# A four-layer graph network in float32: whole row sums on VectorE in the first layer; in the attention layer exponentials that stay in PSUM, and small work and row masks on GpSimd

## The chip, the cores and the metric

One Trainium2 chip, one of its cores. The metric is the device time of one execution in microseconds (us); less is better. The kernel before takes 2944.01 us, the median of 3 runs (2941.85 to 2944.47).

## What is computed

`x` is 4096x128, `adj` a dense 4096x4096 float32 matrix without negative entries. Four layers follow each other; after each, `x = layernorm(x + layer(x))`. Only the first two matter here.

```python
# layer 0
h = x @ W.T + b
A = adj + eye
r = A.sum(axis=1) ** -0.5
out = (r[:, None] * A * r[None, :]) @ h
# layer 1, for each of 3 heads (adj with its diagonal cleared, called a)
hW = x @ W_head
e_plus = leaky_relu(concat([(a > 0) @ hW, (a < 0) @ hW]) @ v)
att = softmax(where(a > 0, e_plus[None, :], -9e15), axis=1)
support += (att * a) @ hW
# then two GRU cells on the supports
```

Layer 2 is a cosine attention over all pairs, layer 3 two products with `adj`. Neither is touched.

## The kernel before, in words

All of it is written by engine: each layer has one program for each engine, and semaphores order them. A tile is 128 rows of `adj` or `x`; there are 32. A block is the 128x4096 transposed slice of `adj` that belongs to a tile (2 MB), read over SyncE's queue (SP).

**Layer 0** (L185 to L495). For each block k, VectorE (DVE) folds its four quarters of 1024 columns into `acc` with three additions (`partial`, L430 to L432) and from k = 8 on once more to 512 columns (L435). TensorE (PE) sums over the partitions by multiplying the 8 or 4 tiles of 128 columns that are left with a column of ones (`sum_of`, L315). VectorE adds 1 and takes the reciprocal (`inverse_sum`, L444 to L447), ScalarE (ACT) looks for negative entries and takes the root (`negative_and_root`, L387, L391), GpSimd (POOL) refines the root in small steps (L288 to L296), ScalarE scales tile k of `g` (L396), and TensorE adds the products of tile k to all rows that are there (`product`, L308). Ahead of that, TensorE makes `h` in eight groups of four tiles: a product with W (L347), and one of the identity with the bias (L348); ScalarE copies each group to `g` (L407).

**Attention** (L965 to L1300). The loop goes over the tiles t, and in a tile over Q = 12 chunks q: 3 heads times 4 chunks of 1024 columns of the block. Chunk q goes through three engines:

- TensorE `exponents` (L1205): 8 bfloat16 products into two PSUM banks. Chunks alternate between banks 0, 1 and 2, 3.
- ScalarE (L1278): exponential, from PSUM to `expd` in SBUF, one of 3 buffers.
- VectorE `weigh` (L1107): `min(expd, 1) * block` to `wgt` in SBUF, one of 3 buffers.
- TensorE `weighted_sum` (L1217): 8 float32 products with `hW`, summed in bank 4 or 5.

TensorE runs `exponents` two chunks ahead of `weighted_sum`; before exponents of q + 2 it waits until the exponential of q has left the banks.

Beside this pipeline runs the preparation of later tiles. The rows of tile t + 3 arrive over SP's queue, and ScalarE turns them into masks (`row_mask`, L1255, two halves of 2048). VectorE sets the diagonal (L1047) and for tile t + 2 adds masks and scores and takes the minimum (`row_piece`, L1060, one of 6 after each second `weigh`, two SBUF inputs of 2048 columns). ScalarE takes the exponentials of these pieces and sums them (`row_sum`, L1266). From the minima VectorE builds `mcol` for tile t + 1 in eight small steps (`beyond` L1090, `max_step` L1080, L1082), TensorE transposes it (`turn_max`, L1228), ScalarE copies it to `mrow` (L1271). VectorE inverts the sums (`inverse_step`, L1116, L1121, L1124) and, after the tile, scales and adds the three heads' sums (`combine_step`, L1135, L1138); SP stores them (L1019). GpSimd does nothing in this loop.

The order on each engine is written out by hand: the bodies say after which chunk each small step stands.

```python
for q in range(Q):                      # VectorE, cut
    if q % 2 == 1 and left >= 2: row_ready(t + 2, q // 2)
    weigh(t, u, q)
    if q % 2 == 1 and left >= 2: row_piece(t + 2, u, q // 2)
for q in range(Q):                      # TensorE, cut
    exponents(t, u, q + 2)
    weighted_sum(t, u, q)
```

## Time and profile before

| What | Value |
|---|---|
| Median of 3 runs | 2944.01 us |
| Profiled execution, its own time | 2940.49 us |
| Its span, first to last instruction | 2938.7 us |
| Busy: TensorE, its weight loads, VectorE, ScalarE, GpSimd | 88%, 86%, 55%, 48%, 4% |
| Mean granted TensorE clock, as a share of full speed | 0.957 |
| Layer 0 | about 0 to 345 us |
| Attention loop, first to last `weigh` | 817 to 1832 us |
| HBM read | 506.5 MB |

The shares are means over layers with different limits: VectorE is nearly idle in the last 500 us and busiest in the attention loop. The time of the profiled execution lies 1.8 us above its span, and 3.5 us below the median.

### The profile page before, as it was taken

Reading aid. Unit: us, or ns where it says so; the run is one execution under the profiler, and the core shown is the slowest. Engines: PE = TensorE matmul, PEld = TensorE weight load, DVE = VectorE, ACT = ScalarE, POOL = GpSimd, SP = SyncE. Lnnn points to the kernel's source line nnn. Section 1 sums busy time; section 2 is a strip of 40 time slices with the busy share of each in tenths; the row PEclk is TensorE's granted clock in tenths of the full one; section 3 lists DMA queues with packets and bytes.
Section 4 is the critical chain, followed back from the end, with each engine's and each line's share of the span. In section 5 each row is a group of like instructions: output and inputs, shape, how many; then the busy total and the mean of one; then the engine's idle time right before and its main releaser. Section 6 shows DMA issues by size and latency. Waiting matters only on the chain. (4 is left out here: it accounts for less than half of the span.)

```text
span 2938.7 us, 58469 instructions
## 1 busy us (share of the span) xinstructions
PE 2590.6 (88%) x24077; PEld 2523.6 (86%) x24077; DVE 1624.8 (55%) x2654; ACT 1422.2 (48%) x1639; POOL 123.4 (4%) x268
## 2 busy tenths in 40 slices
PE   6999899995288898889889889659999997999997
PEld 6899889994278888888888889559999996999997
DVE  3773323325789999999999996663333333000001
ACT  5662120002588888888888885255555552000000
POOL 2561000000000000000000000000000000000000
PEclk8999899997699999999999999879999998999999
DMA  9685447743324223323422320233333315877874
GB/s 373 226 321 215 171 180 259 260 164 139 132 95 167 116 117 150 139 117 125 164 116 117 150 112 32 99 145 144 143 143 143 143 58 220 295 289 291 298 294 171
DMA packets 54059, 516.56 MB, mean 176 GB/s; under 512 B 6048, under 2 KB 15808, under 8 KB 23744
## 3 DMA queue, kind: packets, MB, share of 16 engines
q1 hardware_dynamic: 53616, 514.91, 46.3%
q8 instruction: 76, 1.25, 0.2%
q14 instruction: 31, 0.25, 0.0%
q10 hardware_dynamic: 336, 0.15, 0.0%
HBM read 506.50 MB, written 8.54 MB: 175 GB/s over the span
## 5 line engine op out<-in xcount | busy, mean ns | idle before, releaser
L1217 PE MATMUL banks<-hW,wgt 128*128 128x128 f32 x6144 | 780.5, 280 | 99.2 <-DVE wgt L1107 98.9
L1217 PEld LDWEIGHTS banks<-hW,wgt 128*128 128x128 f32 x6144 | 716.8, 192 | 125.4 <-DVE wgt L1107 107.8
L1107 DVE SCALAR_TENSOR_TENSOR wgt<-expd,at 128x1024 f32<-128x1024 f32 x384 | 465.3, 1219 | 74.9 <-ACT expd L1278 56.3
L1060 DVE CUSTOM_DVE_ANT_0 score<-row,ebc 128x2048 f32<-128x2048 f32 x192 | 438.3, 2284 | 7.4 <-ACT score L1266 7.3
L1278 ACT ACTIVATE expd<-banks 128x1024 f32<-128x1024 f32 x384 | 389.6, 1037 | 59.7 <-PE banks L1205 42.1
L1266 ACT ACTIVATE score<-score,stats 128x2048 f32<-128x2048 f32 x192 | 386.8, 2015 | 2.5 <-DVE stats L1067 2.5
L1630 DVE TENSOR_TENSOR wgt<-expd,blk 128x1024 f32<-128x1024 f32 x128 | 156.7, 1225 | 294.4 <-ACT expd L1611 294.4
L1578 PE MATMUL banks<-x_ones,wgt 128*128 128x129 f32 x2048 | 257.9, 278 | 3.3 <-DVE wgt L1630 3.3
L1205 PE MATMUL banks<-mrow,prow 128*128 128x128 bf16 x3072 | 235.4, 220 | 21.5 <-ACT expd L1278 19.1
L1567 PE MATMUL banks<-xhT 128*128 (+1 forms) x2048 | 249.2, 275 | 0.9 <-PEq L1493 0.9
L1731 PE MATMUL banks<-x,blk 128*128 128x128 f32 x2048 | 231.8, 277 | 15.1 <-PEq L1642 15.1
L1731 PEld LDWEIGHTS banks<-x,blk 128*128 128x128 f32 x2048 | 231.6, 194 | 15.3 <-issue 15.3
L1578 PEld LDWEIGHTS banks<-x_ones,wgt 128*128 128x128 f32 x2048 | 238.4, 191 | 6.5 <-DVE wgt L1630 3.7
L1598 ACT ACTIVATE tnh<-banks,bscale 128x1024 f32<-128x1024 f32 x128 | 142.5, 1114 | 201.8 <-PE banks L1567 201.7
L1567 PEld LDWEIGHTS banks<-xhT 128*128 128x128 f32 x2048 | 238.5, 192 | 1.1 <-issue 1.1
L144 ACT ACTIVATE col<-col 128x32 f32<-128x32 f32 x4 | 0.9, 229 | 490.1 <-DVE col L114 490.1
L1731 PE MATMUL banks<-xhT,blk 128*128 128x128 f32 x2048 | 229.0, 275 | 0.6 <-DVE xhT L1752 0.6
L1731 PEld LDWEIGHTS banks<-xhT,blk 128*128 128x128 f32 x2048 | 228.8, 192 | 0.8 <-DVE xhT L1752 0.8
L1205 PEld LDWEIGHTS banks<-mrow,prow 128*128 128x128 bf16 x3072 | 204.2, 99 | 26.2 <-ACT expd L1278 19.3
L778 PE MATMUL banks<-x,ebc 128*128 128x128 f32 x1536 | 177.5, 276 | 2.5 <-DVE ebc L109 1.9
L778 PEld LDWEIGHTS banks<-x,ebc 128*128 128x128 f32 x1536 | 173.3, 192 | 3.7 <-issue 3.7
L1611 ACT ACTIVATE expd<-tnh 128x1024 f32<-128x1024 f32 x128 | 133.9, 1047 | 0.0
(264 smaller groups left out, 2523.5 us busy)
## 6 DMA issues: line engine op xcount, KB each, us to landing
blk<-in_adjT_blk_dram SPq DMA_DIRECT2D x64, 2048.0 KB, 7.7
row<-in_adj_dram SPq DMA_DIRECT2D x32, 2048.0 KB, 10.4
at<-in_adjT_blk_dram SPq DMA_DIRECT2D x32, 2048.0 KB, 7.8
blk<-in_adj_cols_dram SPq DMA_DIRECT2D x32, 2048.0 KB, 7.8
ebc<-in_adjT_blk_dram SPq DMA_DIRECT2D x27, 2048.0 KB, 7.8
at_block<-in_adjT_blk_dram SPq DMA_DIRECT2D x18, 2048.0 KB, 7.9
ring_last<-in_adjT_blk_dram SPq DMA_DIRECT2D x8, 2048.0 KB, 7.8
row<-in_adjT_blk_dram SPq DMA_DIRECT2D x7, 2048.0 KB, 9.3
```

What stands on the lines that cost most here:

```text
L778: last = nc.tensor.matmul(ps[:, u % 2, 0:D], ring[u][:, j * P:(j + 1) * P], x[:, j * P:(j + 1) * P], start=(j == 0), stop=(j == NT - 1))
L1060: nc.vector.tensor_tensor_reduce(score[:, slot * RCH:(slot + 1) * RCH], row_of(u, half), ebc[:, h * N + half * RCH:h * N + (half + 1) * RC ...
L1107: nc.vector.scalar_tensor_tensor(out=wgt[q % WGT][:, :], in0=expd[q % EXPD][:, :], scalar=1.0, in1=blk[u][:, c * CH:(c + 1) * CH], op0=ALU ...
L1205: last = nc.tensor.matmul(ps[:, 2 * (q % 2) + k // 4, (k % 4) * P:(k % 4 + 1) * P], prow[:, j * P:(j + 1) * P], mrow[u][:, h * P:(h + 1) * P],
L1217: last = nc.tensor.matmul(ps[:, 4 + u, h * D:(h + 1) * D], wgt[q % WGT][:, k * P:(k + 1) * P], hW[:, (j * HEADS + h) * D:(j * HEADS + h + ...
L1266: nc.scalar.activation(piece, piece, ACT.Exp, scale=-1.0, bias=nmax[u][:, h:h + 1], accum_out=den[u][:, k:k + 1]).then_inc(s_den, 1)
L1278: nc.scalar.activation(expd[q % EXPD][:, :], ps[:, 2 * (q % 2):2 * (q % 2) + 2, :] .rearrange("p a c -> p (a c)"), ACT.Exp).then_inc(s_r, 1)
L1567: last = nc.tensor.matmul(ps[:, 2 * (q % 2) + k // 4, (k % 4) * P:(k % 4 + 1) * P], xhT[:, j * P:(j + 1) * P], xhT[:, bass.ts(t, P)], star ...
L1578: last = nc.tensor.matmul(ps[:, 4 + u % 2, 0:XW], wgt[q % 2][:, k * P:(k + 1) * P], x1s[:, j * XW:(j + 1) * XW], start=(j == 0), stop=(j = ...
L1598: nc.scalar.activation(tnh[q % 2][:, :], ps[:, 2 * (q % 2):2 * (q % 2) + 2, :] .rearrange("p a c -> p (a c)"), ACT.Tanh, scale=bs[:, 0:1]) ...
L1630: nc.vector.tensor_tensor(wgt[q % 2][:, :], expd[q % 2][:, :], blk[u][:, q * CH:(q + 1) * CH], ALU.mult).then_inc(s_b, 1)
L1731: last = nc.tensor.matmul(ps[:, u % 2, 0:D], ring[u][:, j * P:(j + 1) * P], operand[:, j * P:(j + 1) * P], start=(j == 0), stop=(j == NT - 1))
```

## The change

Layer 0: `partial` goes on to fold (1024, 512, 256 columns) until 128 are left, so `sum_of` is one product; the bias product is gone, and VectorE adds the bias while it copies `h` from PSUM to `g` (four groups after block 1, four after block 2), which ScalarE did before.

Attention: ScalarE writes the exponential back into the PSUM banks that it read, `weigh` reads it there, and the chunks use three pairs of banks (0 to 5) in turn; TensorE runs three chunks ahead and waits for `weigh` of the chunk that had the banks. `wgt` has 4 buffers. Bank 6 or 7 takes the weighted sums and the transposed `mcol`. The row masks (now four pieces of 1024, each waiting for the `row_piece` of the tile before of the same number), the eight steps of `mcol`, two of the three steps of the inverse and the adding of heads stand on GpSimd; the scaling of heads stands on ScalarE (`scale_sum`). On VectorE, `invert` (the reciprocal) is left.

```diff
-                        n = summed_tiles(k)
-                        for i in range(n):
-                            last = nc.tensor.matmul(ps[:, LAST_BANK, SUM_AT + k:SUM_AT + k + 1],
-                                                    acc[:, i * P:(i + 1) * P], ones[:, :],
-                                                    start=(i == 0), stop=(i == n - 1))
-                        last.then_inc(s_sum, 1)
+                        nc.tensor.matmul(ps[:, LAST_BANK, SUM_AT + k:SUM_AT + k + 1], acc[:, 0:P], ones[:, :], start=True,
+                                         stop=True).then_inc(s_sum, 1)
...
-                            nc.tensor.matmul(where, xT[:, t * P:(t + 1) * P], w[:, :], start=True, stop=False)
-                            last = nc.tensor.matmul(where, ident[:, :], b[:, :], start=False, stop=True)
+                            last = nc.tensor.matmul(where, xT[:, t * P:(t + 1) * P], w[:, :], start=True, stop=True)
...
-                        if summed_tiles(k) == 4:
-                            link(last)
-                            last = nc.vector.tensor_tensor(acc[:, 0:QUARTER // 2], acc[:, 0:QUARTER // 2], acc[:, QUARTER // 2:],
-                                                           ALU.add)
+                        for width in (4 * P, 2 * P):
+                            link(nc.vector.tensor_tensor(acc[:, 0:width], acc[:, 0:width], acc[:, width:2 * width],
+                                                         ALU.add))
+                        last = nc.vector.tensor_tensor(acc[:, 0:P], acc[:, 0:P], acc[:, P:2 * P], ALU.add)
...
+                        for q in range(4 * k - 4, 4 * k) if k in (1, 2) else ():
+                            dve.wait_ge(s_h, q + 1)
+                            nc.vector.tensor_tensor(
+                                g[:, q * 512:(q + 1) * 512].rearrange("p (k c) -> p k c", c=D),
+                                ps[:, 2 + q % 2, :].rearrange("p (k c) -> p k c", c=D),
+                                b[:, :].rearrange("p (a c) -> p a c", a=1).broadcast_to([P, 4, D]),
+                                ALU.add).then_inc(s_hev, 1)
...
-            SLOTS, EXPD, WGT = 3, 3, 3
+            SLOTS, BANKS, WGT = 3, 3, 4
+            MASKS = 4
+            MCH = N // MASKS
...
-                                nc.vector.scalar_tensor_tensor(out=wgt[q % WGT][:, :], in0=expd[q % EXPD][:, :],
+                                nc.vector.scalar_tensor_tensor(out=wgt[q % WGT][:, :], in0=ps[:, 2 * (q % BANKS):2 * (q % BANKS) + 2, :]
+                                                               .rearrange("p a c -> p (a c)"),
...
-                                wait_from(pe, s_r, t * Q + q - 1)
+                                wait_from(pe, s_b, t * Q + q + 1 - BANKS)
...
-                                    if q == 3 and left:
-                                        turn_max(t + 1)
+                                    if q == 6 and left:
+                                        turn_max(t + 1, 1 - u)
...
-                                    nc.scalar.activation(expd[q % EXPD][:, :], ps[:, 2 * (q % 2):2 * (q % 2) + 2, :]
-                                                         .rearrange("p a c -> p (a c)"), ACT.Exp).then_inc(s_r, 1)
+                                    nc.scalar.activation(at, at, ACT.Exp).then_inc(s_r, 1)
...
-                                    if q == 4 and left:
+                                    if q in (2, 4, 6) and later:
+                                        scale_sum(t - 1, 1 - u, q // 2 - 1)
+                                    if q == 8 and left:
                                         max_row(t + 1, 1 - u)
-                                    if q in (8, 10) and left >= 3:
-                                        row_mask(t + 3, 1 - u, q // 2 - 4)
...
+                            def row_mask(t, u, m):
+
+                                if m == 0:
+                                    pool.wait_ge(s_row[u], (t - u) * 8 + 16)
+                                piece = row[:, u * N + m * MCH:u * N + (m + 1) * MCH]
+                                nc.gpsimd.tensor_scalar(piece, piece, 0.0, None, ALU.is_equal).then_inc(s_mask, 1)
...
+                            def body(t, u, left):
+                                if left:
+                                    shift_rows(t + 1, 1 - u)
+                                if not (isinstance(t, int) and t == 0):
+                                    add_heads(t - 1)
+                                for m in range(MASKS):
+                                    if left >= 3:
+                                        pool.wait_ge(s_top, (t + 2) * PIECES + m + 1)
+                                        row_mask(t + 3, 1 - u, m)
+                                    if left and m == 1:
+                                        for n in range(2):
+                                            sum_step(t + 1, 1 - u, n)
```

`shift_rows` holds the three `beyond` and five `max_step`, with the same operands as before; `add_heads` two 128x128 additions; `sum_step` an addition and a `max`, `mult` on 128x3.

How the instructions move, at two places. First VectorE, tile 1 of the attention, chunks 4 to 7 (`at` is the block, `score` the row pieces, `col` the heads' sums). Before:

```order
L1107 SCALAR_TENSOR_TENSOR wgt<-expd,at 128x1024
L109 SCALAR_TENSOR_TENSOR at<-ident,at 128x128
L1135 TENSOR_SCALAR col<-banks,stats 128x128
L1107 SCALAR_TENSOR_TENSOR wgt<-expd,at 128x1024
L1060 ISA score,stats<-row,ebc 128x2048
L1060 ISA stats 128x1
L1138 SCALAR_TENSOR_TENSOR col<-banks,stats,col 128x128
L1107 SCALAR_TENSOR_TENSOR wgt<-expd,at 128x1024
L1138 SCALAR_TENSOR_TENSOR col<-banks,stats,col 128x128
L1107 SCALAR_TENSOR_TENSOR wgt<-expd,at 128x1024
```

Changed:

```order
L1081 SCALAR_TENSOR_TENSOR wgt<-banks,at 128x1024
L109 SCALAR_TENSOR_TENSOR at<-ident,at 128x128
L1081 SCALAR_TENSOR_TENSOR wgt<-banks,at 128x1024
L1057 ISA score,stats<-row,ebc 128x2048
L1057 ISA stats 128x1
L1081 SCALAR_TENSOR_TENSOR wgt<-banks,at 128x1024 x2
```

The three instructions of `combine_step` are gone from between the chunks, and `weigh` reads `banks` (PSUM) in place of `expd`.

Second GpSimd, one tile of the changed attention loop (`es_sum` is the sum over heads); before, there is no row there.

```order
L1260 TENSOR_SCALAR mcol<-stats 128x36 x3
L1250 CAST mcol<-stats 128x3
L1252 TENSOR_TENSOR stats<-stats,mcol 128x3
L1250 CAST mcol<-stats 128x3
L1252 TENSOR_TENSOR stats<-stats,mcol 128x3
L1250 CAST mcol<-stats 128x3
L1278 TENSOR_TENSOR es_sum<-es_sum,col 128x128
L1280 TENSOR_TENSOR es_sum<-es_sum,col 128x128
L1238 TENSOR_SCALAR row<-row 128x1024 x2
L1269 TENSOR_TENSOR stats<-stats 128x3
L1273 TENSOR_SCALAR stats<-stats 128x3
L1238 TENSOR_SCALAR row<-row 128x1024 x2
```

These 16 instructions a tile are new on GpSimd: 12 small ones and 4 masks.

## Rows read from the trace of the kernel before

**Rows 1.** One line's instructions, one a tile: duration ns, first and last start.

```profile
L1271 ACT COPY mrow<-banks x32: 454/478/480, 795.3 to 1789.9; 128x384 bf16<-128x384 bf16 x32
```

**Rows 2.** Stretches: length, busy time of PE, PEld, DVE, ACT, POOL; clock, DMA, GB/s.

```profile
100.00:240.00 140.00, 131.90 (x1114) 130.60 (x1115) 98.66 (x146) 92.26 (x126) 81.74 (x147) 0.95 0.80 298
240.00:340.00 100.00, 99.76 (x894) 99.53 (x893) 30.44 (x141) 15.91 (x37) 2.95 (x12) 1.00 0.54 199
1182.00:1506.00 324.00, 290.01 (x2942) 279.95 (x2940) 304.55 (x434) 272.89 (x273) 0.00 (x0) 1.00 0.33 131
1799.00:1829.00 30.00, 30.00 (x318) 29.84 (x317) 17.07 (x18) 13.31 (x13) 0.00 (x0) 1.00 0.01 3
```

**Rows 3.** Groups by line, the page: busy us, mean ns, idle before and its releaser.

```profile
L1107 DVE SCALAR_TENSOR_TENSOR wgt<-expd,at 128x1024 f32<-128x1024 f32 x384 | 465.3, 1219 | 74.9 <-ACT expd L1278 56.3
L1060 DVE CUSTOM_DVE_ANT_0 score<-row,ebc 128x2048 f32<-128x2048 f32 x192 | 438.3, 2284 | 7.4 <-ACT score L1266 7.3
```

**Rows 4.** Timeline, TensorE in the last tile: start us, us.

```profile
1799.12 0.61 PE L1205 MATMUL banks<-mrow,prow 128*128 128x128 bf16 x8
1801.41 0.61 PE L1205 MATMUL banks<-mrow,prow 128*128 128x128 bf16 x8
```

**Rows 5.** Groups by line, 500 to 1800 us: ScalarE's masks, TensorE's transposes.

```profile
L1255 ACT ACTIVATE row<-row 128x2048 f32<-128x2048 f32 x64 | 123.6, 1936 | 13.9 <-DMA row<-in_adj_dram 7.5 <-PEq L922 6.4
L1228 PE MATMUL banks<-identb,mcol 128*128 128x128 bf16 x96 | 10.7, 221 | 37.0 <-DVE mcol L1080 37.0
```

**Rows 6.** Timeline in layer 0: ScalarE's scaling of g, tiles 10, 11 and 27, 28.

```profile
107.05 0.40 ACT L396 ACTIVATE ns<-ns,rinv 128x128 f32<-128x128 f32 x1 [1.64 <-POOL rinv L296]
113.10 0.40 ACT L396 ACTIVATE ns<-ns,rinv 128x128 f32<-128x128 f32 x1 [1.63 <-POOL rinv L296]
...
217.59 0.40 ACT L396 ACTIVATE ns<-ns,rinv 128x128 f32<-128x128 f32 x1 [2.73 <-POOL rinv L296]
224.53 0.40 ACT L396 ACTIVATE ns<-ns,rinv 128x128 f32<-128x128 f32 x1 [2.52 <-POOL rinv L296]
```

**Rows 7.** Groups by line, 500 to 1800 us: VectorE's small steps in attention.

```profile
L1138 DVE SCALAR_TENSOR_TENSOR col<-banks,stats,col 128x128 f32<-128x128 f32 x60 | 20.7, 345 | 0.0
L1090 DVE TENSOR_SCALAR mcol<-levels,stats 128x36 bf16<-128x36 f32 x96 | 17.0, 236 | 0.1
L1080 DVE CAST mcol<-stats 128x3 bf16<-128x3 f32 x96 | 16.2, 169 | 2.2
L1135 DVE TENSOR_SCALAR col<-banks,stats 128x128 f32<-128x128 f32 x30 | 10.3, 344 | 0.0
L1082 DVE TENSOR_TENSOR stats<-stats,mcol 128x3 f32<-128x3 f32 x64 | 10.1, 158 | 0.2
```

**Rows 8.** Groups by line, the page's view: a VectorE addition with one input in PSUM.

```profile
L576 DVE TENSOR_TENSOR edge_pre<-banks,edge_bias 128x1024 f32<-128x1024 f32 x16 | 19.0, 1217 | 10.1 <-PE banks L537 10.1
```

**Rows 9.** Groups by line, GpSimd: two small instructions and a wide one.

```profile
L289 POOL TENSOR_SCALAR root<-root 128x1 f32<-128x1 f32 x32 | 35.4, 1106 | 2.6
L294 POOL TENSOR_SCALAR root<-root 128x1 f32<-128x1 f32 x32 | 6.1, 191 | 2.8
L281 POOL TENSOR_SCALAR_AFFINE_SELECT ident<-ident 128x128 f32<-128x128 f32 x1 | 0.3, 292 | 0.2 <-POOL identb L278 0.2
```

**Rows 10.** Timeline in layer 0: GpSimd's step beside VectorE's addition.

```profile
114.99 1.23 DVE L431 TENSOR_TENSOR prow<-prow,at_block 128x1024 f32<-128x1024 f32 x1
115.13 1.17 POOL L289 TENSOR_SCALAR root<-root 128x1 f32<-128x1 f32 x1
```

**Rows 11.** DMA issues, the page: KB each, us from issue to landing.

```profile
row<-in_adj_dram SPq DMA_DIRECT2D x32, 2048.0 KB, 10.4
```

**Rows 12.** Groups by line, 0 to 380 us: sums, bias products and the third fold.

```profile
L315 PE MATMUL banks<-ones,prow 128*128 128x1 f32 x320 | 44.2, 263 | 30.5 <-DVE prow L432 22.9 <-DVE prow L435 7.7
L348 PE MATMUL banks<-b,ident 128*128 128x128 f32 x64 | 13.8, 302 | 0.0
L435 DVE TENSOR_TENSOR prow<-prow 128x512 f32<-128x512 f32 x24 | 16.6, 692 | 0.8
```

More of the change, by code:

```diff
@@ L969, in build @@
                 score = sb("score", [P, SLOTS * RCH], c=cl)
-                expd = [sb(f"expd{i}", [P, CH], c=cl) for i in range(EXPD)]
                 wgt = [sb(f"wgt{i}", [P, CH], c=cl) for i in range(WGT)]
@@ L974, in build @@
                 Q = HEADS * NCH
-                es = [col[:, i * D:(i + 1) * D] for i in range(2)]
+                es = sb("es_sum", [P, D], c=cl)
+                es_parts = [col[:, 0:D], col[:, D:2 * D], es[:, :]]
                 den = [stats[:, i * PIECES:(i + 1) * PIECES] for i in range(2)]
@@ L987, in build @@
                     "part_steps", "mcol", "mcol_T", "mrow", "exponent", "expd", "weighted", "summed")]
-                s_e, s_es = sem("gat_es_steps"), sem("gat_es")
-                s_eout = [sem(f"gat_es_out{i}") for i in range(2)]
+                s_ec, s_e, s_es, s_eout = [sem(f"gat_es_{k}") for k in ("scaled", "steps", "summed", "out")]
                 s_dz, s_rz, s_inv = sem("gat_diag_cleared"), sem("gat_row_diag_masked"), sem("gat_inverse_steps")
@@ L1036, in _ @@
                                 store(NT - 2 + u, u)
-                            for u in range(2):
-                                sp.wait_ge(s_eout[u], 16 * NT // 2)
+                            sp.wait_ge(s_eout, 16 * NT)
                     @block.vector
@@ L1154, in _ @@
                                     row_piece(t, t, k)
-                                for h in range(HEADS):
-                                    beyond(t, t, h)
-                                for n in range(5):
-                                    max_step(t, t, n)
                                 if t == 0:
@@ L1162, in body @@
                             def body(t, u, left):
-                                later = not (isinstance(t, int) and t == 0)
-                                split = left and later
                                 for q in range(Q):
@@ L1181, in body @@
                                         clear_diagonal(t + 1, 1 - u, (t + 1 - (1 - u)) * 8 + 16)
-                                    if 4 <= q < 4 + HEADS and later:
-                                        combine_step(t - 1, 1 - u, q - 4)
-                                    if 1 <= q < 4 and not later:
-                                        inverse_step(0, 0, q - 1)
-                                    if 7 <= q < 10 and left:
-                                        inverse_step(t + 1, 1 - u, q - 7)
-                                if not left:
-                                    for h in range(HEADS):
-                                        combine_step(t, u, h)
+                                    if q == 0 and isinstance(t, int) and t == 0:
+                                        invert(0, 0)
+                                    if q == 10 and left:
+                                        invert(t + 1, 1 - u)
                             blocks(dve, body)
@@ L1294, in _ @@
                             max_row(0, 0)
-                            for half in range(HALVES):
-                                row_mask(2, 0, half)
                             for k in range(PIECES):
```

176 lines of the change are left out of this document (90 added, 86 removed).

## Prediction

> **What bounds the kernel now.** I read the table of stretches first, then the groups by line, then the timeline of a few microseconds in each place that the change touches. The attention loop goes over 32 tiles, and one ScalarE copy stands in each: from its first to its last start there are 994.6 us and 31 intervals, so a tile takes 32.08 us [rows 1]. That is a third of the kernel, and nearly all of the change is in it. A stretch of 324 us in the loop's middle holds 10.1 such tiles [rows 2]. A tile of it has VectorE busy for 304.55 / 10.1 = 30.2 us, TensorE for 28.7, ScalarE for 27.0, GpSimd for 0. So VectorE is the bound, with 1.9 us idle in a tile, and behind it come two engines with little room. What makes VectorE wait is mostly the exponential (56.3 us in all, 1.8 a tile [rows 3]): with two pairs of banks, ScalarE can't be far ahead.
>
> How fast TensorE could go shows in the last tile, where VectorE has no row pieces left: TensorE is busy for 30.00 of 30 us at full clock [rows 2], and its groups of exponents start 2.29 us apart [rows 4]. Twelve chunks are 27.5 us; the transposes add 10.7 / 32 = 0.33 [rows 5]. No tile can be shorter than 27.8 us.
>
> In layer 0 two things alternate. Between tiles 10 and 11 the scalings of `g` are 6.05 us apart, and ScalarE waits 1.63 us for GpSimd in each [rows 6]: a loop from ScalarE over GpSimd back to ScalarE, which the change leaves alone. Between tiles 27 and 28 they are 6.94 us apart [rows 6], and TensorE is the bound: 94% busy from 100 to 240 us, 99.8% from 240 to 340 [rows 2]. Whatever TensorE is spared before 240 us while it is the bound arrives whole at the layer's end.
>
> **Attention, VectorE.** Removed, for each tile: three `beyond` 17.0 / 32 = 0.53 us, three casts 0.51, two subtractions 0.32, the scaling 10.3 / 30 = 0.34, two multiply-adds 20.7 / 30 = 0.69, and one reduction and one step on 128x3, 0.16 each as the subtractions [rows 7]. Together 2.7 us. What stays is 30.2 - 2.7 = 27.5 us.
>
> `weigh` now reads one input from PSUM. The nearest row is the bias addition of the GRU, also 128x1024 float32 with one input in PSUM: 1217 ns [rows 8], where `weigh` from SBUF takes 1219 [rows 3]. I add nothing.
>
> **Attention, ScalarE.** It loses two masks of 1.94 us [rows 5] and gets three scalings of 128x128; the nearest row is the scaling of `g`, 0.40 us [rows 6]. 27.0 - 3.9 + 1.2 = 24.3 us. An exponential that goes back to PSUM has no row; it would have to be 0.3 us longer than to SBUF (12 x 0.3 = 3.6) before ScalarE came up to the others. I take it as equal.
>
> **Attention, the waits.** Three pairs of banks and four `wgt` buffers let `exponents` of q + 3 start once `weigh` of q has let go of the banks. From there the loop back to VectorE is 0.6 us on TensorE and one exponential, and VectorE needs it only three chunks (7 us) later, so the 1.9 us of idle time should mostly go. New waits come in its place: ScalarE's first scaling stands behind the last weighted sum of the tile before, its copy of `mrow` behind transposes that TensorE now issues at chunk 6 and not 3, and GpSimd's adding of heads behind ScalarE's third scaling. Behind each of them stand exponentials or masks, but each has several us of slack. I leave 0.6 us of idle time in a tile.
>
> **Attention, GpSimd.** Here the trace of before has no row: the loop doesn't use the engine. What it has comes from layer 0. A GpSimd step on 128x1 takes 191 ns when VectorE is quiet, and the step with the same shape that stands beside VectorE's additions takes 1106 [rows 9]. In the timeline it starts 0.14 us after an addition with two SBUF inputs and ends 0.08 us after it (116.30 and 116.22 us) [rows 10]: it doesn't run slowly, it is held until the addition is over. That is the price of this change, since both engines now work side by side. The Trainium skill, page "SBUF — State Buffer", section "Who interferes with whom", has the rule for it: a VectorE instruction with two SBUF inputs and a GpSimd instruction that reads SBUF exclude each other for their whole length, and one with at most one SBUF input is free of this. By that rule, the trace agrees for the first half; no row here shows the second.
>
> I take it that the hold works both ways (nothing on GpSimd before is long enough to show it on VectorE): a mask and a `row_piece` (two SBUF inputs, 2.28 us, six a tile [rows 3]) exclude each other, and whoever comes second waits. Between two pieces there are two `weigh`, 2.44 us, in which GpSimd is free if PSUM operands don't lock it out. The masks come in pairs, since `sum_step` stands between the second and the third, and since the row of tile t + 3 is requested at the tile's start, takes 10.4 us [rows 11], and lands when the first two are already allowed. A pair costs VectorE what of it sticks out of 2.44 us.
>
> How long is a mask of 128x1024? The only wide instruction that reads is `affine_select`, 128x128 in 292 ns [rows 9]. Against the 191 ns of one column this is 0.8 ns a column, and 1024 columns take 1.0 us; if I spread all 292 ns over its 128 columns, they take 2.3 us. These are my bounds. I take 1.5 us, the middle in ratio, since neither way of spreading is right. The page "GPSIMD Engine Reference" of the Trainium skill, section "Elementwise — side-by-side cycle accounting", gives about 1.8 cycles an element at 1.2 GHz for a good loop (an estimate of 1.54 us here) and 1.03 where the port is the limit (0.88 us). With 0.88 us the pair would fit, and the sum would be that of the first rival.
>
> At 1.5 us a pair sticks out by 2 x 1.5 - 2.44 = 0.56, twice a tile 1.1 us. At 1.0 it is nothing, at 2.3 it is 4.3. The twelve small steps (0.2 to 0.3 us each) fit beside the chunks. GpSimd's own work, some 9 us a tile, is far below the period.
>
> The period: 27.5 + 1.1 + 0.6 = 29.2 us on VectorE, against 27.8 on TensorE and 24.3 on ScalarE. For 29 intervals that is 846.8 us; the last two, without pieces and masks, go at TensorE's 27.8, 55.6. Together 902 for the 994.6 of before: **93 us less**.
>
> The loop's beginning: the masks of tiles 0 and 1 go from ScalarE to GpSimd, 4 x 1.5 = 6.0 against 3.9 us for the first, which VectorE waits for; in exchange ScalarE doesn't hold its sums behind the masks of tile 2. I count 0, with 5 us to both sides.
>
> **Layer 0.** On TensorE, 320 records of sums in 44.2 us become 64, and 64 records of bias products (13.8 us) go [rows 12]. On VectorE three folds come for k < 8, two for later k: 0.69 for 512 columns [rows 12], some 0.4 and 0.3 for 256 and 128, so 1.4 and 0.7 us a block; and eight copies of `h` of 512 columns, 0.7 each.
> Before the loop, `h` and sums 1 and 2: TensorE is spared 13.8 + 28 x 0.138 = 17.7 us, VectorE gets 2 x 1.4 + 8 x 0.7 = 8.4, in series with it. I count half of the net 9.3, 5 us, since VectorE also waits for the second block's arrival there.
> For k up to about 15 the ScalarE-GpSimd loop is the bound: 0. From there to k = 31, TensorE is the bound in about half of the tiles, and is spared 6 x 0.138 = 0.8 us in each: 6 us. Together **11 us less**. Bounds: nothing (the folds take the place of the products), and 25 us (TensorE bound in all tiles from 8 on, and the whole of the net at the start).
>
> **The sum.** 93 + 11 = 104. From the profiled execution's 2940.5 us that gives 2836.5; the median lies 3.5 us above it, so the forecast for the median is **2840 us**, 3.5% below 2944. Its own range is 2815 to 2865 (a mask of 1.0 to 1.8 us, layer 0 from nothing to 25).
>
> **The rivals.**
> *TensorE is the bound at once* (0.15). If the mask takes 1.0 us or less, the lock costs nothing, and a tile falls to 27.9. For it: the slope of `affine_select` [rows 9], and TensorE's even pace when it isn't held up [rows 4]. Against it: two engines with 27.5 and 27.8 us of work would have to mesh without a gap. 29 x 27.9 + 55.6 = 865, 130 less, with layer 0 141: 2803 us.
> *The gain is lost in the order of waits* (0.19). ScalarE and GpSimd have one queue each. If ScalarE stands before the last weighted sum or the transposes, the next exponentials are late, and VectorE idles as before (1.9 us); with a lock of 1.1 the period is 30.5. For it: the wait for exponentials is the largest that VectorE has now [rows 3]. 29 x 30.5 + 55.6 = 940, 54 less, with layer 0 65: 2879 us.
> *GpSimd's work comes on top of VectorE's* (0.06). If the lock also holds against `weigh`, each GpSimd instruction takes its time out of VectorE's, which never rests: 4 x 1.5 for the masks, and some 3 us for the twelve small steps. The period is 27.5 + 9 + 0.6 = 37.1, and 29 x (37.1 - 32.08) = 146 us more, less 4 at the end and 11 in layer 0: 3075 us. It decides from the point at which GpSimd takes over 4.6 us a tile from VectorE (32.08 - 27.5 = 4.6, with no idle time left): then this change is slower. For it: all GpSimd steps of before beside an addition are held [rows 9, 10]. Against it: these additions all have two SBUF inputs.
>
> **Chances and range.** 0.60 for the forecast, 0.15, 0.19 and 0.06 for the rivals. The first three are faster. Within 0.2% (6 us, about what a measurement of this kernel tells from no change) lies only a narrow band between the second and third rival: 0.01. Faster 0.93, slower 0.06. The range goes from 2800, which takes in the first rival, to 2895, which takes in the second with a layer 0 that gives nothing.
>
> **What would show it.** Right: a tile of 28.5 to 29.8 us, VectorE over 95% busy in the loop's middle, masks on GpSimd of about 1.5 us when free, some `row_piece` or gaps before them longer by up to 1 us, `weigh` still at 1.22 us, TensorE's share over 93%. In layer 0 the scaling of tile 28 comes some 8 us earlier than at 224.5 us. Wrong: `weigh` or the exponential longer from PSUM; masks over 2.3 us; VectorE waiting for ScalarE behind its scalings; `row_piece` at 3 us and more.

## The result, and the profile after

The change makes the kernel faster: 2878.31 us, the median of 4 runs (2876.45 to 2880.06), against 2942.93 (2938.41 to 2944.47) in the same comparison. The ratio is 0.9783, with a 95% interval of 0.9766 to 0.98: 65 us less, where 104 were forecast. The time lies in the range of 2800 to 2895 us, but outside the forecast's own range of 2815 to 2865.

Where the time went shows in three landmarks, each the start of an instruction in both profiles, and in the span:

| Landmark | Before, us | After, us | Gained in the part |
|---|---|---|---|
| attention, VectorE's first memset | 770.42 | 761.21 | 9.2 (layer 0) |
| first `weigh` | 816.8 | 815.5 | -7.9 (the loop's beginning) |
| first product of the node GRU, after the loop | 1851.64 | 1785.11 | 65.2 (the loop) |
| span | 2938.7 | 2875.1 | -2.9 (the rest) |

Forecast were 11, 0 and 93 us for the first three. The stretches of [rows 2] of the profile after (length, busy time of PE, PEld, DVE, ACT, POOL; clock):

```profile
100.00:240.00 140.00, 124.54 (x1042) 121.83 (x1041) 114.01 (x189) 95.43 (x131) 80.48 (x149) 0.96 0.78 292
240.00:340.00 100.00, 95.23 (x852) 94.82 (x850) 35.09 (x168) 13.65 (x38) 0.96 (x5) 0.99 0.54 199
1182.00:1506.00 324.00, 308.02 (x3161) 297.67 (x3158) 305.29 (x325) 264.60 (x300) 234.19 (x168) 1.00 0.35 136
```

The same stretch of 324 us now holds 10.8 tiles of 30.02 us. A tile has VectorE busy for 28.3 us, TensorE for 28.5, ScalarE for 24.5 (24.3 was the forecast) and GpSimd for 21.7, where "some 9" was written. VectorE is at 94%, not over 95% as the forecast wanted: both heavy engines have 1.5 to 1.7 us of idle time in a tile. The groups by line of the page after, in the columns of [rows 3]:

```profile
L1081 DVE SCALAR_TENSOR_TENSOR wgt<-banks,at 128x1024 f32<-128x1024 f32 x384 | 459.9, 1217 | 44.0 <-ACT banks L1211 35.8
L1057 DVE CUSTOM_DVE_ANT_0 score<-row,ebc 128x2048 f32<-128x2048 f32 x192 | 441.4, 2300 | 4.7 <-ACT score L1188 4.7
L1238 POOL TENSOR_SCALAR row<-row 128x1024 f32<-128x1024 f32 x128 | 411.1, 3228 | 117.8 <-POOLq L919 107.1
L1211 ACT ACTIVATE banks<-banks 128x1024 f32<-128x1024 f32 x384 | 380.9, 1003 | 51.3 <-PE banks L1136 51.2
```

`weigh` takes 1217 ns from PSUM (1219 before), the exponential within PSUM 1003. VectorE's wait for exponentials fell from 56.3 to 35.8 us, and most of what is left lies outside the loop's middle. The surprise is the mask (L1238), 3228 ns on average. One instruction's row, and that of VectorE's `row_diagonal` (duration min/median/max in ns, first and last start; then who was waited for, in us and times):

```profile
L1238 POOL TENSOR_SCALAR row<-row x128: 2766/2785/4746, 761.3 to 1682.2; 128x1024 f32<-128x1024 f32 x128
...
L1044 DVE TENSOR_TENSOR row<-row,ident x32: 281/293/1044, 772.4 to 1686.2; 128x128 f32 x26, 128x128 f32<-128x128 f32 x6
...
  POOL row L1238: 41.4, 29
```

A mask that nothing holds takes 2.77 us. It was to be 1.5, with bounds of 1.0 and 2.3. And `row_diagonal`, which had no wait in the working, waits for a mask in 29 of 32 tiles. The table of waits between 1000 and 1700 us (us in total, times, longest):

```profile
POOL es_sum L1278 <- ACT es_sum L1203: 185.0, 24, 7.8
...
DVE row L1044 <- POOL row L1238: 25.3, 23, 1.3
```

GpSimd, busy for 21.7 of 30 us, stands idle for 7.8 us in each tile, before `add_heads`, and yet is late for VectorE. How both can be shows in the timeline, cut to the instructions of one tile that matter here (start us, us; in brackets the idle time before it and what ended it):

```profile
1206.54 0.29 DVE L1044 TENSOR_TENSOR row<-row,ident 128x128 f32 x1 [1.33 <-POOL row L1238]
1218.63 1.69 POOL L1278 TENSOR_TENSOR es_sum<-es_sum,col 128x128 f32<-128x128 f32 x1 [7.75 <-ACT es_sum L1203]
1220.40 0.46 POOL L1280 TENSOR_TENSOR es_sum<-es_sum,col 128x128 f32<-128x128 f32 x1
1220.83 6.29 POOL L1238 TENSOR_SCALAR row<-row 128x1024 f32<-128x1024 f32 x2
1222.20 2.28 DVE L1057 CUSTOM_DVE_ANT_0 score<-row,ebc 128x2048 f32<-128x2048 f32 x1
1226.96 2.28 DVE L1057 CUSTOM_DVE_ANT_0 score<-row,ebc 128x2048 f32<-128x2048 f32 x1
1227.09 2.21 POOL L1269 TENSOR_TENSOR stats<-stats 128x3 f32<-128x3 f32 x1
1229.38 0.26 POOL L1273 TENSOR_SCALAR stats<-stats 128x3 f32<-128x3 f32 x1
1229.72 6.68 POOL L1238 TENSOR_SCALAR row<-row 128x1024 f32<-128x1024 f32 x2
1236.56 0.29 DVE L1044 TENSOR_TENSOR row<-row,ident 128x128 f32 x1 [0.83 <-POOL row L1238]
```

From `row_diagonal` at 1206.54 VectorE's chunks lead to ScalarE's third scaling, and `add_heads` starts 12.1 us later. From there everything on GpSimd is in one row: adding 2.2 us, two masks 6.3, the steps on the sums 2.6 (most of it held by a `row_piece`), two masks 6.7. They end at 1236.40, and the next tile's `row_diagonal` starts at 1236.56: 12.1 + 17.8 and a hand-over make the 30.0 us of a tile. So theory A, made after the result: **the tile is set by a ring through GpSimd, which exists because a mask takes 2.77 us and because all four stand behind the wait for the scaling.** The rival (B): VectorE, TensorE and ScalarE with their hand-overs set 30 us, and the wait for the mask only shows their slack.

The loop's beginning, the same view:

```profile
761.21 0.22 DVE L1091 MEMSET mcol<- 128x192 uint32 x1 [3.04 <-PEq L919]
761.30 23.20 POOL L1238 TENSOR_SCALAR row<-row 128x1024 f32<-128x1024 f32 x8 [107.11 <-POOLq L919]
...
772.42 1.04 DVE L1044 TENSOR_TENSOR row<-row,ident 128x128 f32<-128x128 f32 x1 [10.75 <-POOL row L1238]
773.50 2.29 DVE L1057 CUSTOM_DVE_ANT_0 score<-row,ebc 128x2048 f32<-128x2048 f32 x1
775.71 3.12 DVE L1057 CUSTOM_DVE_ANT_0 score<-row,ebc 128x2048 f32<-128x2048 f32 x1
```

VectorE stands 10.75 us before its first instruction on a row, until the four masks of tile 0 are made.

### The profile page after: what moved, and what is told of

Same layout as the page of the kernel before. It is cut to its first block and busy times, and to the rows that moved or that the text cites. A ratio compares the mean times of both kernels' runs of the same rounds, so it can differ in the third digit from the quotient of the medians.

```text
span 2875.1 us, 57415 instructions
## 1 busy us (share of the span) xinstructions
PE 2547.2 (89%) x23757; PEld 2480.4 (86%) x23757; DVE 1596.6 (56%) x2318; ACT 1336.6 (46%) x1663; POOL 794.1 (28%) x780
## 5 line engine op out<-in xcount | busy, mean ns | idle before, releaser
L1146 PE MATMUL banks<-hW,wgt 128*128 128x128 f32 x6144 | 770.8, 279 | 0.0
L1081 DVE SCALAR_TENSOR_TENSOR wgt<-banks,at 128x1024 f32<-128x1024 f32 x384 | 459.9, 1217 | 44.0 <-ACT banks L1211 35.8
L1238 POOL TENSOR_SCALAR row<-row 128x1024 f32<-128x1024 f32 x128 | 411.1, 3228 | 117.8 <-POOLq L919 107.1
L1211 ACT ACTIVATE banks<-banks 128x1024 f32<-128x1024 f32 x384 | 380.9, 1003 | 51.3 <-PE banks L1136 51.2
L1136 PEld LDWEIGHTS banks<-mrow,prow 128*128 128x128 bf16 x3072 | 190.6, 99 | 86.4 <-DVE wgt L1081 78.8
```

The source lines that it names most:

```text
L1081: nc.vector.scalar_tensor_tensor(out=wgt[q % WGT][:, :], in0=ps[:, 2 * (q % BANKS):2 * (q % BANKS) + 2, :] .rearrange("p a c -> p (a c)"), ...
L1136: last = nc.tensor.matmul(ps[:, 2 * (q % BANKS) + k // 4, (k % 4) * P:(k % 4 + 1) * P], prow[:, j * P:(j + 1) * P], mrow[u][:, h * P:(h + ...
L1146: last = nc.tensor.matmul(ps[:, 6 + u, h * D:(h + 1) * D], wgt[q % WGT][:, k * P:(k + 1) * P], hW[:, (j * HEADS + h) * D:(j * HEADS + h + ...
L1211: nc.scalar.activation(at, at, ACT.Exp).then_inc(s_r, 1)
L1238: nc.gpsimd.tensor_scalar(piece, piece, 0.0, None, ALU.is_equal).then_inc(s_mask, 1)
```

## The experiments

All ran beside the kernel before, which took 2939.3 to 2943.9 us in the runs beside experiments 1, 2, 3 and 8, and 2937.1 to 2943.7 beside the others. The order here is that of the argument.

### 1. Only layer 0

The kernel before, with the new layer 0 and the old attention.

> Edit: the kernel before with the change's layer 0 alone. If the two halves of the change are independent, it gives the 9.2 us by which the attention's first instruction came earlier in the trace of the change: 2934 us. If layer 0 only seems shorter (a gain that the next stages give back), it is 2940 or more.

Measured: 2932.05 us (2930.64 to 2933.55), ratio 0.9967 (0.9954 to 0.9979): 9.9 us less. Layer 0 is worth what its landmark says, and the attention has the rest.

### 2. The masks back on ScalarE

```diff
+ for q in range(Q):                                   # ScalarE
+     if q in (8, 10) and left >= 3: row_mask(t + 3, 1 - u, q // 2 - 4)   # halves, as before
- row_mask(...)                                        # GpSimd, all four
```

> Edit: the row masks go back to ScalarE (two halves of 2048), everything else as changed. Theory A: no wait of the row diagonal; ScalarE has 24.5 + 3.9 = 28.4 us a tile, beside VectorE's 28.3: a tile of 28.8 to 29.5 us, and the beginning of the loop some 7 us earlier: 2835 to 2860 us. Theory B: ScalarE has its in-order waits on top of 28.4 us and becomes the bound, 30.5 us or more a tile: 2890 us or more.

Measured: 2909.15 us (2905.78 to 2912.39), ratio 0.9886 (0.987 to 0.9903). The stretch, and a row of the waits:

```profile
1182.00:1506.00 324.00, 295.28 (x3006) 283.57 (x3006) 292.96 (x312) 292.26 (x314) 49.72 (x128) 1.00 0.36 141
```

```profile
DVE wgt L1081 <- ACT banks L1218: 54.2, 55, 1.2
```

Three engines now have 292 to 295 us of work in 324, and VectorE waits for exponentials for 54.2 us between 1000 and 1700 us. In the kernel before it was half of that in the same stretch:

```profile
DVE wgt L1107 <- ACT expd L1278: 27.6, 44, 0.8
```

The theory B of this run came true: the copies of `mrow` are 31.25 us apart in the loop's middle, over its 30.5. So moving the masks is worth 31 us, even at 2.77 us each: the move itself was no mistake.

### 3. The adding of the heads behind the masks

```diff
-     if not (isinstance(t, int) and t == 0): add_heads(t - 1)    # ahead of the masks
      for m in range(MASKS): ...                                 # masks, steps on the sums
+     if not (isinstance(t, int) and t == 0): add_heads(t - 1)
```

> Edit: on GpSimd, the adding of heads of tile t-1 stands behind the four masks and not ahead of them. Theory A (GpSimd's chain sets the tile: it waits 7.7 us a tile for ScalarE's third scaling, and only then begins four masks of 2.8 us, for the last of which VectorE's row diagonal waits): the wait for the mask goes, a tile falls from 30.02 us to about 28.7 (VectorE's 28.3 busy and some idle time), 29 x 1.3 = 38 us less, 2840 us. Theory B (the tile is set by VectorE and TensorE that do not mesh; GpSimd is late only since all is): the mask's wait goes over into others, the tile stays at 30.0 and the time at 2878 within 6 us.

Measured: 2882.52 us (2878.97 to 2883.75), ratio 0.9798 (0.9781 to 0.9814). By its time alone this speaks for B. The waits and the timeline say otherwise:

```profile
POOL row L1238 <- DMA row<-in_adj_dram: 208.5, 23, 9.8
...
DVE row L1044 <- POOL row L1238: 25.2, 23, 1.3
```

```profile
1207.31 0.45 POOL L1280 TENSOR_TENSOR es_sum<-es_sum,col 128x128 f32<-128x128 f32 x1
1207.96 0.36 SPq L1017 DMA_DIRECT2D support_spill<-es_sum  x1
1209.48 0.33 SPq L1013 DMA_DIRECT2D row<-in_adj_dram  x1
1221.23 6.43 POOL L1238 TENSOR_SCALAR row<-row 128x1024 f32<-128x1024 f32 x2 [8.99 <-DMA row<-in_adj_dram]
```

The kernel still has a ring through GpSimd, by another way. The sum is now added late, the store of it waits on SP's queue, and the request for the next row stands behind the store: it goes out at 1209.48, where the changed kernel sends it at 1203.95. The row lands at 1221.2, and the masks start as late as in the changed kernel. The wait for the scaling (7.8 us) has become a wait for a row (9.0 us). This run couldn't tell A from B, and showed which order could: sums added early enough for the store, masks not behind them.

### 4. The adding of the heads between the masks

```diff
      for m in range(MASKS):
          ...                                                    # mask m
          if left and m == 1: ...                                # steps on the sums
+         if m == 1 and not (isinstance(t, int) and t == 0): add_heads(t - 1)
```

> Only the order of GpSimd's work inside a tile changes: the rows for the next maxima, masks 0 and 1, the two steps on the sums, then the adding of the heads (which waits for ScalarE's third scaling), then masks 2 and 3. Theory A (a chain through GpSimd sets the tile: it waits 7.8 us for ScalarE's third scaling while the adjacency row for its masks has already landed about 10 us after its issue, and VectorE's row_diagonal then waits 1.3 us for the last mask): the first two masks now run in that wait, the last one ends 4 to 6 us earlier, VectorE's wait of 1.3 us a tile is gone, a tile takes 28.6 to 28.9 us in place of 30.0, and the program 2840 to 2850 us. The store on SP's queue stays in time, unlike in the first experiment. Theory B (VectorE's own work and its hand-over with ScalarE and TensorE set the tile, and the wait for the mask is only where their slack shows): the wait of row_diagonal moves to the weighing's wait for the exponentials, a tile stays at 29.8 to 30.1 us, and the program at 2872 to 2880 us.

Measured: 2846.97 us (2845.64 to 2848.57), ratio 0.9686 (0.9673 to 0.97). The stretch, and GpSimd in a tile:

```profile
1182.00:1506.00 324.00, 316.88 (x3262) 307.61 (x3260) 316.27 (x338) 275.29 (x315) 208.66 (x182) 1.00 0.37 145
```

```profile
1191.92 1.20 POOL L1260 TENSOR_SCALAR mcol<-stats 128x36 bf16<-128x36 f32 x3 [2.21 <-DVE stats L1064]
...
1202.02 7.15 POOL L1238 TENSOR_SCALAR row<-row 128x1024 f32<-128x1024 f32 x2 [7.60 <-DMA row<-in_adj_dram]
...
1211.49 0.46 POOL L1278 TENSOR_TENSOR es_sum<-es_sum,col 128x128 f32<-128x128 f32 x1
1212.03 0.46 POOL L1280 TENSOR_TENSOR es_sum<-es_sum,col 128x128 f32<-128x128 f32 x1
1212.45 5.95 POOL L1238 TENSOR_SCALAR row<-row 128x1024 f32<-128x1024 f32 x2
1220.61 1.20 POOL L1260 TENSOR_SCALAR mcol<-stats 128x36 bf16<-128x36 f32 x3 [2.21 <-DVE stats L1064]
```

The first masks run while the scaling isn't ready, `add_heads` finds it done and waits for nothing, and the last mask ends at 1218.4, 2.2 us before GpSimd's next step is even allowed. This tile takes 28.69 us (1191.92 to 1220.61), but it is a short one: the copies of `mrow` are 28.97 us apart on average in the loop's middle, a little over the 28.6 to 28.9 expected. VectorE and TensorE are 98% busy. `row_diagonal` waits for a mask only in the first tile. From the first `weigh` to the node GRU it is 939.5 us (815.1 to 1754.60), against 1034.8 before: 95 us less, where 93 were forecast for the loop. B has fallen.

The tiles' lengths say the same. In the kernel before they alternate between 31.9 and 32.4 us, and here they vary from 28.6 to 29.6. In the changed kernel all in the middle are 30.02, and the wait for the mask takes 1.33 and 0.83 us in turn: a wait that takes up the difference from tile to tile is one that sets the period.

### 5. Tile 0's masks on ScalarE

The kernel of experiment 4, in which ScalarE makes the four masks of tile 0 before its first sums, with a semaphore of their own.

```diff
+ for m in range(MASKS):                                         # ScalarE, ahead of the loop
+     nc.scalar.activation(piece, piece, ACT.Relu, scale=-2.0**126, bias=1.0).then_inc(s_mask0, 1)
- for t in range(2):                                             # GpSimd
-     for m in range(MASKS): row_mask(t, t, m)
+ for m in range(MASKS): row_mask(1, 1, m)
```

> The previous kernel with one more edit: the four masks of tile 0 are made by ScalarE (about 3.8 us in all before the loop) in place of GpSimd (11.1 us, 761.3 to 772.4), with a semaphore of their own; GpSimd starts with the masks of tile 1. Theory A (the 7.9 us that the change lost ahead of the loop are the four masks on GpSimd before VectorE's first piece): VectorE's first piece starts about 7 us earlier, and its pieces are no longer than 2.4 us where they met back-to-back masks (2.9 to 3.1 us), so the program is 7 to 9 us faster than the previous kernel, 2833 to 2842 us if that one is at 2840 to 2850. Theory B (the loss ahead of the loop lies in the loading of the rows and of the blocks, so earlier masks only wait elsewhere): 0 to 2 us faster than the previous kernel.

Measured: 2839.89 us (2839.67 to 2841.48), ratio 0.9663 (0.965 to 0.9676), 7.1 us faster than experiment 4, and the fastest version that computes the whole. VectorE's first instructions on a row, and the masks on both engines (cut):

```profile
760.84 3.89 ACT L1227 ACTIVATE row<-row 128x1024 f32<-128x1024 f32 x4 [6.71 <-PEq L919]
764.84 0.29 DVE L1047 TENSOR_TENSOR row<-row,ident 128x128 f32<-128x128 f32 x1 [3.69 <-ACT row L1227]
765.17 2.29 DVE L1060 CUSTOM_DVE_ANT_0 score<-row,ebc 128x2048 f32<-128x2048 f32 x1
767.38 2.29 DVE L1060 CUSTOM_DVE_ANT_0 score<-row,ebc 128x2048 f32<-128x2048 f32 x1
768.16 13.27 POOL L1245 TENSOR_SCALAR row<-row 128x1024 f32<-128x1024 f32 x4 [114.32 <-DMA row<-in_adj_dram]
...
769.78 2.93 DVE L1060 CUSTOM_DVE_ANT_0 score<-row,ebc 128x2048 f32<-128x2048 f32 x1
```

The first mask-bound wait is 3.69 us in place of 10.75. One part of what was expected missed: the pieces aren't at most 2.4 us. The first two are 2.29, and the later ones, which now meet the masks of tile 1, 2.92 to 3.11 as in the changed kernel. The gain comes from the earlier start: the first piece starts at 765.17, and at 773.18 in experiment 4.

### 6. Masks of half the width, in the order of the change

Each mask covers 512 of its 1024 columns; nothing else differs from the changed kernel. The rest of the row stays unmasked.

```diff
- piece = row[:, u * N + m * MCH:u * N + (m + 1) * MCH]
+ piece = row[:, u * N + m * MCH:u * N + m * MCH + MCH // 2]
```

> The changed kernel, in which each of the four masks of a tile covers the first 512 of its 1024 columns; the other half of the row stays as loaded, so the output is another one. The order of all work is that of the changed kernel. Theory A (the mask's length is the step that failed: 2.77 us where 1.5 was forecast, and with it the chain through GpSimd became as long as the tile): a mask takes 1.4 to 1.5 us when free, the last one ends over 4 us earlier, VectorE's wait for it is gone, a tile takes 28.6 to 29.2 us and the program 2840 to 2855 us, without any change of order; ahead of the loop some 5 us come back too, since tile 0's masks take half as long, so rather 2835 to 2850. Theory B (the order of waits makes the miss whatever a mask takes: GpSimd stands behind ScalarE's third scaling, 7.8 us a tile): VectorE still waits in each tile, a tile takes 29.7 us or more, the program 2865 us or more.

Measured: 2834.88 us (2833.61 to 2835.01), ratio 0.9642 (0.9626 to 0.9658).

```profile
L1238 POOL TENSOR_SCALAR row<-row x128: 1486/1504/3547, 760.9 to 1637.1; 128x512 f32<-128x512 f32 x128
...
  DVE row L1044: 5.6, 1
```

A free mask takes 1.49 us, just what the forecast had put down, and the program lands 5 us from the forecast of 2840. GpSimd's wait for the third scaling is still there, and has grown (257.9 us between 1000 and 1700 us in place of 185.0), but VectorE doesn't wait for a mask in any tile but the first. From the first `weigh` (807.3) to the node GRU (1743.55) it is 936 us, with tiles of 28.85 us on average; the first `weigh` also comes 8 us earlier than in experiment 4 (815.1). So the order of the change costs nothing if masks are short, and long masks cost nothing in another order (experiment 4): it takes both.

### 7. Another operation in the mask

```diff
- nc.gpsimd.tensor_scalar(piece, piece, 0.0, None, ALU.is_equal).then_inc(s_mask, 1)
+ nc.gpsimd.tensor_scalar(piece, piece, 0.0, None, ALU.mult).then_inc(s_mask, 1)
```

> The changed kernel with a multiplication by 0 in place of the comparison with 0 in the mask, same shape and place; every entry then counts as an edge, so the output is another one. It asks what makes the mask 2.77 us long. Theory A (the comparison is slow on GpSimd): the multiplication takes 1.0 to 1.8 us for 128x1024, and the time falls to 2835 to 2855 us. Theory B (any tensor_scalar with float32 on GpSimd goes at about 2.6 ns a column): 2.7 to 2.8 us and 2872 to 2885 us.

One run: 2874.79 us, and the row of the multiplication:

```profile
L1238 POOL TENSOR_SCALAR row<-row x128: 2767/2794/4747, 761.8 to 1681.4; 128x1024 f32<-128x1024 f32 x128
```

The comparison isn't what is slow; the price belongs to the width. With experiment 6, 512 columns more cost 2.767 - 1.486 = 1.28 us, 2.5 ns a column, and 0.2 us stay for the instruction itself.

### 8. `weigh` with both inputs in SBUF

The changed kernel, with the exponentials written to three buffers in SBUF. For room, `wgt` has three buffers and not four.

```diff
- nc.scalar.activation(at, at, ACT.Exp).then_inc(s_r, 1)
+ wait_from(act, s_b, t * Q + q + 1 - EXPD)
+ nc.scalar.activation(expd[q % EXPD][:, :], at, ACT.Exp).then_inc(s_r, 1)
# VectorE: in0=expd[q % EXPD][:, :] in place of the banks; WGT 4 -> 3
```

> Edit: ScalarE writes the exponentials to three buffers in SBUF as before, and weigh has two SBUF inputs; all else as changed. Theory A with the lock by SBUF inputs: GpSimd's instructions are now held by each weigh too (1.2 us), so its 16 instructions a tile come later by 0.6 us or more each; with GpSimd's chain as the bound a tile takes 35 us or more: above 3000 us, small steps on GpSimd of 1 us and more. Rival (an input in PSUM makes no difference to GpSimd): the tile stays at 30.0 us, small steps as in the change, 2878 us within 10.

Measured: 2959.82 us (2959.37 to 2961.53), ratio 1.0059 (1.0042 to 1.0075): 82 us slower than the change, and 0.6% slower than before. The stretch, `weigh` in it, the timeline and the mask's row:

```profile
1182.00:1506.00 324.00, 283.06 (x2880) 271.29 (x2880) 309.35 (x298) 243.09 (x278) 297.77 (x158) 1.00 0.32 127
```

```profile
L1082 DVE SCALAR_TENSOR_TENSOR wgt<-expd,at 128x1024 f32<-128x1024 f32 x119 | 163.5, 1393 | 5.8 <-ACT expd L1212 2.8 <-PE banks L1146 2.7
```

```profile
1203.32 1.22 DVE L1082 SCALAR_TENSOR_TENSOR wgt<-expd,at 128x1024 f32<-128x1024 f32 x1
1203.59 7.75 POOL L1239 TENSOR_SCALAR row<-row 128x1024 f32<-128x1024 f32 x2
1204.54 1.97 DVE L1082 SCALAR_TENSOR_TENSOR wgt<-expd,at 128x1024 f32<-128x1024 f32 x1
```

```profile
L1239 POOL TENSOR_SCALAR row<-row x128: 2767/3586/4742, 763.2 to 1765.0; 128x1024 f32<-128x1024 f32 x128
```

With two SBUF inputs `weigh` meets GpSimd: one that follows the start of a mask takes 1.97 us for 1.22, the median mask goes from 2785 to 3586 ns, and GpSimd is 92% busy. In the changed kernel `weigh` is 1191 to 1226 ns throughout. The Trainium skill, page "SBUF — State Buffer", section "Who interferes with whom", says that a VectorE instruction with at most one SBUF input, outside its two-port modes, doesn't contend with GpSimd; here the two kernels agree with it.

The size missed: over 3000 us and tiles of 35 us or more were expected, and a tile is 32.76 us, 2.74 more than in the changed kernel. It shows in VectorE's busy time, which the expectation had left out: 31.3 us of a tile in place of 28.3, since a `weigh` takes 1393 ns on average (1217 in the same stretch of the changed kernel) and a `row_piece` 2421 (2280 there). That leaves little to the missing buffer of `wgt`: VectorE is idle for 1.5 us a tile, less than the 1.7 of the changed kernel, and its waits for the weighted sum to free a buffer come to 22.7 us in the whole loop. The ring is still there: `row_diagonal` waits for a mask 0.8 us a tile. No run changed the buffers alone.

## Why the prediction was right in sign and 38 us off in size

**What bounded the kernel, and the floor.** Right: VectorE first, TensorE close behind. VectorE's relief was smaller than the 2.7 us of 30.2 that were summed [rows 7]: it is busy for 28.3 us a tile, in experiment 4 too (316.27 in 324 us, by 28.97), so 1.9 us went. The sum added durations, and the durations of neighbours on VectorE overlap: in the changed kernel a `weigh` of 1.22 us starts at 1199.14 and the next instruction at 1200.28. In the stretch of 324 us the durations add up to 329.3 us before, where the engine is busy for 304.55, and to 322.0 after, for 305.29. By durations a tile has lost about the 2.7 us; 0.9 of them ran beside other instructions. Idle time stayed at 1.7 us where 0.6 were left for it; 1.1 of that is the wait for the mask (25.3 us in 23 tiles), and without it experiment 4 has 0.7. Its tile of 28.97 us is near the forecast's 29.2 by luck: the relief was 0.8 too large, and the lock, 1.1, too large by about as much.

**`weigh` and the exponential in PSUM.** Right: 1217 ns as in [rows 8]; the exponential came out at 1003 ns, no longer than to SBUF. Experiment 8 shows that keeping it in PSUM is worth far more than its instruction time: it keeps `weigh` out of GpSimd's way.

**The mask.** This is the step that failed: "I take 1.5 us, the middle in ratio". It measured 2.77, over the upper bound of 2.3. The bound came from `affine_select`, 128x128 in 292 ns [rows 9], and was thought safe because all of the 292 ns were spread over the columns. It wasn't: at the mask's 2.5 ns a column 128 columns would already take 320 ns, without anything for the instruction itself. A row of a different operation was no bound. The two figures that the prediction has from the page "GPSIMD Engine Reference" of the Trainium skill, section "Elementwise — side-by-side cycle accounting" (estimates of 1.54 and 0.88 us) are both far below the 2.77 measured; the measurement decides; the same section also has 4497 ns for a two-input addition of 2048 float32 columns, and half of it, an estimate of 2.25 us for 1024, is nearer and still too short.

**The place of the price.** The second half of the miss. The mask was only weighed against VectorE (what sticks out of 2.44 us between two pieces, 1.1 us a tile). "GpSimd's own work, some 9 us a tile, is far below the period" took it for idle; it is 21.7 us, in one queue, behind a wait that was seen ("GpSimd's adding of heads behind ScalarE's third scaling") and given "several us of slack". With 1.5 us masks that was true (experiment 6); with 2.77 it was not. The steady tile came to 30.02 in place of 29.2 us, some 21 us over 26 tiles; the other 7 of the loop's 28 us lie in its first and last tiles. The first took 36.7 us (33.7 before), and the forecast had counted it as one of 29.2.

**The lock both ways.** Half wrong. GpSimd is held as forecast: a step on 128x3 takes 2.21 us beside a `row_piece` and 0.19 when free. But in the changed kernel VectorE pays almost nothing. A `row_piece` that starts 1.4 us after a mask (1222.20 and 1220.83) takes its usual 2.28 us and the mask its free 2.78, though they overlap for 1.4 us; the next mask, started at 1223.58 while the piece still runs, takes 3.54. Only a piece that meets the mask's start is longer, by up to 0.83 us (3.12, when masks run back to back ahead of the loop). The 1.1 us a tile on VectorE weren't there: a `row_piece` takes 2280 ns in the loop's middle, 2284 before [rows 3]. That depends on where masks start: in experiment 8, where every `weigh` has two SBUF inputs as well, VectorE pays 3.0 us a tile. The prediction drew on the Trainium skill, page "SBUF — State Buffer", section "Who interferes with whom", for the two excluding each other for their whole length (the page calls the shared ports an exclusive lock, and gives the whole instruction for VectorE's two-port modes). Here a `row_piece` holds GpSimd to its own end, and a mask doesn't hold a `row_piece` to its end.

**The loop's beginning.** "I count 0, with 5 us to both sides" measured 7.9 us lost, from the same error: four masks took 11.1 us (761.30 to 772.42), not 6.0, and then hold the pieces up. Experiment 5 gives 7.1 back.

**Layer 0.** Forecast were 11 us less; measured are 9.2 by the landmark and 9.9 alone. Near as that is, it is partly luck. Its parts were off more than its sum. In [rows 6] the scaling of tile 28 stood at 224.53, and 8 us were to be won by then; it stands here:

```profile
220.06 0.40 ACT L387 ACTIVATE ns<-ns,rinv 128x128 f32<-128x128 f32 x1 [2.03 <-POOL rinv L292]
228.28 0.40 ACT L387 ACTIVATE ns<-ns,rinv 128x128 f32<-128x128 f32 x1 [3.80 <-POOL rinv L292]
```

4.5 us earlier. The first scaling came 1.5 us sooner (51.16 to 49.67), not 5. Early tiles are 6.18 us apart, where 6.05 stood [rows 6]: by the timeline, VectorE's folds, its wait for the product of the sum (mostly 0.47 us) and the steps up to the reciprocal fill the 6.18 us, so with the added folds VectorE sets the pace where nothing was counted. The next scaling was 1.1 us nearer (8.22 after 9.33), and the last one, 247.79 before, comes at 241.54. TensorE's share is 89% from 100 to 240 us, and 95% from 240 to 340, where it was 94% and 99.8%: it is no longer the bound in so many tiles.

**The rivals.** The time met that of *the gain is lost in the order of waits*, 2879 us, but not by its mechanism. That rival put the loss into late exponentials on VectorE; between 1000 and 1700 us VectorE waited 0.3 us a tile for them. What it had right is that a wait on an in-order queue eats the gain; it was GpSimd's queue, with the row behind it. That the time still lies in the whole range of 2800 to 2895 us is luck: the range reaches there for this rival's sake, whose way didn't come about. *TensorE is the bound at once* fell with the mask's price, though with masks out of the way the tile comes within 1.2 us of its floor of 27.8 (28.97, and 28.85 in experiment 6). *GpSimd's work comes on top of VectorE's* didn't happen, and experiment 8, slower than before, shows the condition under which it begins: `weigh` reading two inputs from SBUF. There VectorE pays 3.0 us a tile, a third of the 9 that this rival put down.

What stays open: why ahead of the loop the mask's hold on VectorE is 0.65 to 0.83 us of 2.77 (with masks of 512 columns, experiment 6, the pieces are 2.50 and 2.69 us long, so it is 0.2 to 0.4 of 1.49: it grows with the width); what the last 1.2 us above TensorE's floor are, of which 0.25 are a gap of 0.53 us on VectorE once in two tiles; and why the part after the loop is 2.9 us longer.

## What to carry to other kernels

An engine that looks idle for a fourth of the time can still set the period, if all its work stands behind one late wait: add up the ring (who waits for it, what it waits for, all between), not only its busy share. Put the work whose input comes first ahead of the wait, and look at what queue the moved result feeds; behind the masks the same step only moved the wait to the DMA queue (experiment 3), between them it gave 31 us. And where a price has no row of the same kind, a row of another instruction isn't a bound: keep the case of twice that price as a rival, with its ring. A sum of durations overstates what is freed where neighbours overlap: compare it with the engine's busy time.

## What the runs showed of the hardware

- `tensor_scalar` on GpSimd, float32, SBUF to SBUF: 1.49 us for 128x512, 2.77 for 128x1024, the same for a comparison and a multiplication. ScalarE's mask of 128x1024 took 0.97 us (3.89 / 4).
- GpSimd's instruction that starts beside a VectorE instruction with two SBUF inputs waits for its end: a step on 128x3 takes 2.21 us in place of 0.19. The other way, a VectorE instruction at a mask's start got longer by up to 0.83 us (`row_piece`) and 0.87 (`weigh` in experiment 8, 2.09 us).
- `weigh` with one input in PSUM stays at 1191 to 1226 ns beside GpSimd's work; with both in SBUF it takes 1393 on average.
- An exponential that goes back to PSUM takes 1003 ns for 128x1024 and one to SBUF about 1030, so PSUM as its target costs nothing.
